# First stage of a gated scan: statistics in two halves, PSUM copies and the gate's factor on ScalarE, spans written out

### What is the reference?

```python
def _layernorm(x, axis=-1, eps=1e-05): ...

def _L0_attn_ref(x, decay, Wr, br, Wg, bg, Wo, bo, ln_w, ln_b):   # x: (4, 2048, 256)
    decay_factor = sigmoid(decay)
    one_minus = 1.0 - decay_factor
    z = sigmoid(einsum('bld,ed->ble', x, Wg) + bg)
    def step(h, inp):
        x_t, z_t = inp
        error = x_t - (h @ Wr.T + br)
        h_new = decay_factor * h + one_minus * (z_t * error)
        return (h_new, h_new)
    ...                       # scan over time, layer norm of y, projection by Wo

x = x + _L0_attn_ref(_layernorm(x), ...)
x = x + _L0_ffn_ref(_layernorm(x), ...)   # attention with 16 heads, 8 experts, top 2
```

### What does the change do?

The statistics are taken in two halves of 32 tiles. After the first half and eight tiles more, VectorE forms the first half's inverse root and starts on the spans; the remaining 24 tiles are taken six at a time in the first four spans, the second half's variance in span 4 and its inverse root in span 6. ScalarE takes the square root of the second half after span 2. ScalarE copies both halves of the transposed features out of PSUM in one instruction, and multiplies `gain` by `away`. VectorE forms `drive` three spans behind. All spans are written out instead of looped.

```diff
--- before.py
+++ after.py
@@ -84,18 +84,6 @@
     own.add(nc.vector.tensor_tensor(s["rstd"][:, 0:n], s["a"][:, 0:n], s["d"][:, 0:n], ALU.mult))
 
 
-def over_spans(eng, body):
-
-
-    for u in range(2):
-        body(u, u, u == 0, False, False)
-    with eng.Fori(1, SPANS // 2 - 1) as i:
-        for u in range(2):
-            body(i * 2 + u, u, False, False, False)
-    for u in range(2):
-        body(SPANS - 2 + u, u, False, u == 1, True)
-
-
 def normalise_and_gate(nc, k, gate):
 
 
@@ -111,15 +99,18 @@
         PT = TILES // PARTS
         x_in = [sem(f"x_in{c}") for c in range(PARTS)]
         const_in, stats_own, var_ready, root_ready = sem("const_in"), sem("stats_own"), sem("var_ready"), sem("root_ready")
-        decay_ready = sem("decay_ready")
-        xn_ready, xnT_psum, xnT_ready, z_psum, z_ready, drive_own, xnT_act = (
-            sem("xn_ready"), sem("xnT_psum"), sem("xnT_ready"), sem("z_psum"), sem("z_ready"), sem("drive_own"), sem("xnT_act"))
+        decay_ready, away_ready = sem("decay_ready"), sem("away_ready")
+        xn_ready, xnT_psum, xnT_ready, z_psum, z_ready, gain_ready = (
+            sem("xn_ready"), sem("xnT_psum"), sem("xnT_ready"), sem("z_psum"), sem("z_ready"), sem("gain_ready"))
         sums = sb("sums", [P, TILES, 6])
         s = {n: sb(f"st_{n}", [P, TILES]) for n in ("a", "b", "c", "d", "e", "mean", "var", "root", "rstd")}
         xn = sb("xn", [P, 2, 4, D])
         wg = sb("wg", [P, DH, D])
         xnT_ps = ps("xnT_ps", [P, 2, DH, SPAN])
         z_ps = ps("z_ps", [P, 2, DH, SPAN])
+        HT = TILES // 2
+        half = lambda h: {n: a[:, h * HT:(h + 1) * HT] for n, a in s.items()}
+        at = lambda g: slice(g * SPAN, (g + 1) * SPAN)
         block = ctx.enter_context(nc.Block())
 
         @block.sync
@@ -139,109 +130,110 @@
         def _(vec):
             own = Steps(stats_own)
 
-            for c in range(PARTS):
-                vec.wait_ge(x_in[c], 32)
-                for t in range(c * PT, (c + 1) * PT):
+            def sum_tiles(tiles):
+
+                for t in tiles:
+                    if t % PT == 0:
+                        vec.wait_ge(x_in[t // PT], 32)
                     own.add(nc.vector.bn_stats(sums[:, t, :], X[:, t, :]))
-            statistics(nc, vec, own, s, sums, lambda ins: ins.then_inc(var_ready, 1), TILES)
-
+
+            def spread_of(h):
+
+                statistics(nc, vec, own, half(h), sums[:, h * HT:(h + 1) * HT, :], lambda ins: ins.then_inc(var_ready, 1), HT)
+
+            def inverse_of(h):
+
+                vec.wait_ge(root_ready, h + 1)
+                inverse_root(nc, vec, own, half(h), HT)
+                own.wait(vec)
+
+            def normalised(g):
+
+                if g >= 2:
+                    vec.wait_ge(xnT_psum, g - 1)
+                for j in range(4):
+                    t = 4 * g + j
+                    ins = nc.vector.tensor_scalar(xn[:, g % 2, j, :], X[:, t, :], s["mean"][:, t:t + 1], s["rstd"][:, t:t + 1],
+                                                  ALU.subtract, ALU.mult)
+                ins.then_inc(xn_ready, 1)
+
+            def driven(g):
+
+                vec.wait_ge(gain_ready, DH * (g + 1))
+                for m in range(DH):
+                    nc.vector.scalar_tensor_tensor(out=drive[:, m, at(g)], in0=drive[:, m, at(g)], scalar=vec_in[:, V_BR + m:V_BR + m + 1],
+                                                   in1=gain[:, m, at(g)], op0=ALU.subtract, op1=ALU.mult)
+
+            sum_tiles(range(0, HT))
+            spread_of(0)
+            sum_tiles(range(HT, HT + 8))
             vec.wait_ge(decay_ready, 1)
-            own.add(nc.vector.tensor_scalar(k["away"][:], k["keep"][:], -1.0, 1.0, ALU.mult, ALU.add))
-            vec.wait_ge(root_ready, 1)
-            inverse_root(nc, vec, own, s, TILES)
-            own.wait(vec)
-
-            def normalised(g, u):
-
-                for j in range(4):
-                    ins = nc.vector.tensor_scalar(xn[:, u, j, :], X[:, bass.ds(g * 4 + j, 1), :].rearrange("p o d -> p (o d)"),
-                                                  s["mean"][:, bass.ds(g * 4 + j, 1)],
-                                                  s["rstd"][:, bass.ds(g * 4 + j, 1)], ALU.subtract, ALU.mult)
-                ins.then_inc(xn_ready, 1)
-
-            def second_half(g, u):
-
-                vec.wait_ge(xnT_psum, g + 1)
-                nc.vector.tensor_copy(drive[:, 1, bass.ds(g * SPAN, SPAN)], xnT_ps[:, u, 1, :]).then_inc(xnT_ready, 1)
-
-            def gain_and_drive(mine, g):
-
-                vec.wait_ge(z_ready, 2 * g + 6)
-                for m in range(DH):
-                    mine.add(nc.vector.tensor_scalar(gain[:, m, bass.ds(g * SPAN, SPAN)], gain[:, m, bass.ds(g * SPAN, SPAN)],
-                                                     k["away"][:, m:m + 1], None, ALU.mult))
-                mine.wait(vec)
-                for m in range(DH):
-                    mine.add(nc.vector.scalar_tensor_tensor(
-                        out=drive[:, m, bass.ds(g * SPAN, SPAN)], in0=drive[:, m, bass.ds(g * SPAN, SPAN)],
-                        scalar=vec_in[:, V_BR + m:V_BR + m + 1], in1=gain[:, m, bass.ds(g * SPAN, SPAN)],
-                        op0=ALU.subtract, op1=ALU.mult))
-
-            def body(g, u, is_first, is_last, ends):
-                if not is_last:
-                    second_half(g + 1, 1 - u)
-                if not ends:
-                    normalised(g + 2, u)
-                if not is_first:
-                    gain_and_drive(Steps(drive_own, g * 4 - 4), g - 1)
-
-            for u in range(2):
-                normalised(u, u)
-            second_half(0, 0)
-            over_spans(vec, body)
-            gain_and_drive(Steps(drive_own, SPANS * 4 - 4), SPANS - 1)
+            nc.vector.tensor_scalar(k["away"][:], k["keep"][:], -1.0, 1.0, ALU.mult, ALU.add).then_inc(away_ready, 1)
+            inverse_of(0)
+            for g in range(SPANS):
+                normalised(g)
+                if g < 4:
+                    sum_tiles(range(HT + 8 + 6 * g, HT + 14 + 6 * g))
+                if g == 4:
+                    spread_of(1)
+                if g == 6:
+                    inverse_of(1)
+                if g >= 3:
+                    driven(g - 3)
+            for g in range(SPANS - 3, SPANS):
+                driven(g)
 
         @block.scalar
         def _(act):
-
-            act.sem_inc(z_ready, 4)
-            act.wait_ge(var_ready, 1)
-            nc.scalar.activation(s["root"][:], s["var"][:], ACT.Sqrt).then_inc(root_ready, 1)
+            def root_of(h):
+                act.wait_ge(var_ready, h + 1)
+                nc.scalar.activation(half(h)["root"], half(h)["var"], ACT.Sqrt).then_inc(root_ready, 1)
+
+            def copied(g):
+                act.wait_ge(xnT_psum, g + 1)
+                nc.scalar.activation(drive[:, :, at(g)], xnT_ps[:, g % 2, :, :], ACT.Identity).then_inc(xnT_ready, 1)
+
+            root_of(0)
             act.wait_ge(const_in, 48)
             nc.scalar.activation(k["keep"][:], vec_in[:, V_DECAY:V_DECAY + DH], ACT.Sigmoid).then_inc(decay_ready, 1)
-
-            def first_half(g, u):
-                act.wait_ge(xnT_psum, g + 1)
-                nc.scalar.activation(drive[:, 0, bass.ds(g * SPAN, SPAN)], xnT_ps[:, u, 0, :], ACT.Identity).then_inc(xnT_act, 1)
-
-            def body(g, u, is_first, is_last, ends):
-                if not is_last:
-                    first_half(g + 1, 1 - u)
+            act.wait_ge(away_ready, 1)
+            copied(0)
+            for g in range(SPANS):
+                if g + 1 < SPANS:
+                    copied(g + 1)
                 for m in range(DH):
-                    act.wait_ge(z_psum, 2 * g + m + 1)
-                    nc.scalar.activation(gain[:, m, bass.ds(g * SPAN, SPAN)], z_ps[:, u, m, :], ACT.Sigmoid,
+                    act.wait_ge(z_psum, DH * g + m + 1)
+                    nc.scalar.activation(gain[:, m, at(g)], z_ps[:, g % 2, m, :], ACT.Sigmoid,
                                          bias=vec_in[:, V_BG + m:V_BG + m + 1]).then_inc(z_ready, 1)
-
-            first_half(0, 0)
-            over_spans(act, body)
+                for m in range(DH):
+                    act.wait_ge(z_ready, DH * g + m + 1)
+                    nc.scalar.activation(gain[:, m, at(g)], gain[:, m, at(g)], ACT.Copy, scale=k["away"][:, m:m + 1]).then_inc(gain_ready, 1)
+                if g == 2:
+                    root_of(1)
 
         @block.tensor
         def _(pe):
-            def turn(g, u):
+            def turn(g):
 
                 pe.wait_ge(xn_ready, g + 1)
                 for m in range(DH):
                     for j in range(4):
-                        ins = nc.tensor.transpose(xnT_ps[:, u, m, j * P:(j + 1) * P],
-                                                  xn[:, u, j, m * P:(m + 1) * P], k["ident"][:])
```

(22 more changed lines are left out.)

### What did one profiled run look like?

The page is one execution under the profiler, slowest core; times in us unless marked ns, Lnnn a source line. Parts: engine busy times, 40 slices in busy tenths (PEclk is TensorE's granted clock), DMA queues, the critical chain, the costliest instruction groups (busy, mean ns, idle before and its releaser), DMA issues.

```text
span 2843.0 us, 49735 instructions
## 1 busy us (share of the span) xinstructions
PE 2669.4 (94%) x17696; PEld 1300.3 (46%) x17696; DVE 1172.0 (41%) x2469; ACT 2349.6 (83%) x3176; POOL 325.3 (11%) x564
## 2 busy tenths in 40 slices
PE   4888896699999999999999999999999999999999
PEld 2577785453333334533333345333333453333333
DVE  7877778662222223622222236222222362232222
ACT  2577874169999998699999986999999869999998
POOL 0277782400000000100000001000000010000000
PEclk9999998899999999999999999999999999999999
DMA  3000002680404001914040008140400081404000
GB/s 123 4 0 0 0 0 89 230 205 17 57 1 72 1 9 35 233 21 57 1 72 1 8 32 232 25 57 1 72 1 8 24 240 25 57 1 57 1 9 23
DMA packets 78293, 149.51 MB, mean 53 GB/s; under 512 B 9816, under 2 KB 39768, under 8 KB 73368
## 3 DMA queue, kind: packets, MB, share of 16 engines
q1 hardware_dynamic: 78104, 146.96, 23.0%
HBM read 95.35 MB, written 51.45 MB: 52 GB/s over the span
## 4 chain that ended last, share of the span: by engine, by line
PE 76%; DVE 3%; ACT 1%; issue 1%; DMA 0%; DVEq 0%; ACTq 0%
PE att_pv_ps L1045 33%; PE att_s_ps L1034 24%; PE att_x_ps L1066 14%; PE pr_q_ps L766 2%; PE att_x_ps L1054 1%; PE pr_v_ps L775 1%; DVE pr_piece L875 1%; DVE pr_peaks L877 0%; ACT att_probs L1101 0%; PE pr_xT_ps L747 0%; ACT pr_piece L806 0%; DMA pieces<-pr_piece 0%; DVE xt L832 0%; PE pr_xT_ps L762 0%; ACT xt L791 0%
## 5 line engine op out<-in xcount | busy, mean ns | idle before, releaser
L1101 ACT ACTIVATE att_probs<-att_s_ps 128x1024 f32<-128x1024 f32 x2048 | 1939.2, 1031 | 139.4 <-PE att_s_ps L1034 84.8
L1045 PE MATMUL att_pv_ps<-att_probs,values 128*17 128x512 f32 x8192 | 984.8, 598 | 0.0
L1034 PE MATMUL att_s_ps<-qst,kst 50*128 50x512 f32 x4096 | 737.7, 443 | 4.3 <-ACT att_probs L1101 3.1
L1139 DVE TENSOR_TENSOR att_biased<-att_x_ps,att_bpair 128x512 f32<-128x512 f32 x256 | 177.0, 692 | 1130.7 <-PE att_x_ps L1066 1115.1
L1034 PEld LDWEIGHTS att_s_ps<-qst,kst 50*128 50x128 f32 x4096 | 327.8, 185 | 652.7 <-ACT att_probs L1101 612.7
L1066 PE MATMUL att_x_ps<-att_wp,xt 128*128 128x512 f32 x1536 | 425.9, 412 | 0.0
L1045 PEld LDWEIGHTS att_pv_ps<-att_probs,values 128*17 128x17 f32 x8192 | 187.4, 96 | 484.7 <-issue 296.9
L1066 PEld LDWEIGHTS att_x_ps<-att_wp,xt 128*128 128x128 f32 x1536 | 268.7, 188 | 113.7 <-issue 69.3
L328 PE MATMUL sweep_pred<-state,wr 128*128 128x128 f32 x2048 | 271.1, 287 | 49.7 <-DVE state L313 31.1
L328 PEld LDWEIGHTS sweep_pred<-state,wr 128*128 128x128 f32 x2048 | 247.3, 197 | 74.2 <-DVE state L313 53.9
L360 POOL TENSOR_TENSOR sweep_free<-sweep_kept,drive 128x128 f32<-128x128 f32 x512 | 248.9, 513 | 180.5 <-ACT sweep_kept L336 179.4
(11 more groups left out here) (139 smaller groups left out, 1120.8 us busy)
## 6 DMA issues: line engine op xcount, KB each, us to landing
pieces<-pr_piece SPq DMA_DIRECT2D x64, 512.0 KB, 4.0
qst<-pieces SPq DMA_DIRECT2D x72, 256.0 KB
kst<-pieces SPq DMA_DIRECT2D x72, 256.0 KB
xy<-in_x SPq DMA_DIRECT2D x16, 512.0 KB, 7.6
proj_x<-in_x SPq DMA_DIRECT2D x16, 512.0 KB, 4.0
x<-proj_x SPq DMA_DIRECT2D x16, 512.0 KB, 2.9
acc<-x SPq DMA_DIRECT2D x16, 512.0 KB, 5.5
att_wpair<-in_wexp SPq DMA_DIRECT2D x16, 512.0 KB, 24.7
```

The costliest lines, as they stand in the source:

```text
L1034: ins = nc.tensor.matmul(s_ps[:, u % BANKS, h, :], kst[rows, g % 2, pair, kt * P:(kt + 1) * P], qst[rows, g % 2, pair, it * SPAN:(it + 1) ...
L1045: ins = nc.tensor.matmul(pv_ps[32 * h:32 * h + VC, :], values[:, kt, g * GH + h, :], probs[:, (2 * key + h // 2) % SLOTS_OF_PROBS, h % 2, ...
L1101: nc.scalar.activation(probs[:, u % SLOTS_OF_PROBS, :, :], s_ps[:, u % BANKS, :, :], ACT.Exp, scale=HD ** -0.5).then_inc(a["exp_done"].sem, 1)
L1139: nc.vector.tensor_tensor(biased[:], x_ps[:], bpair[:, g % 2, :], ALU.add).then_inc(a["x_taken"].sem, 1)
```

### How long did it take before?

| | value |
|---|---|
| time, median of 3 runs | 2844.57 us (2838.91 to 2845.8) |
| profiled execution's own time / its span | 2844.99 us / 2843.0 us |
| TensorE busy | 2669.4 us (94%) |
| ScalarE busy | 2349.6 us (83%) |
| VectorE busy | 1172.0 us (41%) |
| GpSimd busy | 325.3 us (11%) |
| first gate matmul starts | 40.03 us |
| last `drive` operation ends (110.15 + 1.41) | 111.56 us |

### What happened to the run time?

The edit hardly moved the run time (-0.21%).

The changed kernel takes 2839.16 us (median of 12 runs, 2834.94 to 2841.23) beside 2843.98 us for the kernel before, run with it. The ratio is 0.9979, with a 95% interval of 0.9969 to 0.9988: about 6.0 us faster by the ratio, between 3.4 and 8.8 (the two medians lie 4.8 us apart). That is a real gain, smaller than 0.3%.

The account below looks back on a forecast made before the run. VectorE was taken to bound the kernel up to 35.06 us, then TensorE at 4.30 us a span. The sum 8.0 - 0.4 - 0.7 = 6.9 us off 2844.6 gave 2837.7 us, range 2833.5 to 2843.5.

Parts of the forecast that it names:

- VectorE sets the start: First stage up to 35.06 us: VectorE bounds; normalising after 40 tiles instead of 64 leaves 8.0 us at the first gate matmul.
- The three terms: Stage start: 8.2 us of 24 tiles and a 1.84 us wait leave the path; 2.0 us of six tiles come in.
- TensorE sets the pace after that: Sixteen spans after the start: TensorE is busy throughout, 4.30 us a span, and keeps the pace after the change.
- ScalarE's new load: Each span: wide copy 1.03 us, two sigmoids of 0.69, two scaled copies of 0.60 to 0.70; 3.6 to 3.8 us, under 4.30.
- The strongest way to the other side: Spans: ScalarE's waits for its own results lift its span to 5.3 us, giving 2853.7 us; slower had chance 0.04.
- The square root's table between two sigmoids: ScalarE in the spans: loading the square root's table costs up to 1 us, 0.7 in the sum.
- The end of the stage: Stage end: about 0.4 us lost, as two scaled copies replace VectorE's 0.88 us.
- That the later stages do not change: Everything behind the first stage: no change in time, so the stage's 6.9 us is the whole gain.

### Why was the prediction right, and which of its terms were off?

**The main cause.** The kernel is 0.21% faster (0.25% when run again) because the first stage's chain starts about 9 us earlier and nothing in the stage gives that back. Net of the arrival of the data the stage took 91.5 and 91.7 us in two executions, and 100.6 and 99.6 us in two of the kernel before; most of the difference within a pair is the first span's eight gate matmuls, and without them it is 86.9 us against 95.9, 9.0 us. The whole of the 9 us needs both parts of the change. With ScalarE's new work and the statistics whole, the stage was 100.5 us, as before, and the kernel not faster (ratio 1.0026). With the statistics in halves and VectorE keeping its copies and the gate's factor, the stage was 96.5 us, 4.1 us shorter than before (5.8 us without those eight matmuls), and the kernel not faster either (1.0004). That is shown for the stage; the whole times of these two kernels hold a loss of some 5 and 7 us that no trace explains, so they do not price the parts. Written-out spans are no part of the gain: with a hardware loop over spans 8 to 13 on TensorE and VectorE the changed kernel had the ratio 0.9974, written out 0.9975.

**VectorE sets the start.** The prediction said that 24 tiles at 0.34 us (8.2 us) and a wait of 1.84 us leave the path, and 2.0 us of statistics come between the first and the second normalised span: 8.0 us. Measured, the first gate matmul starts 10.52 us earlier (29.51 after 40.03), of which 1.23 is the earlier arrival of the data in that execution; 9.3 us are the change's. The three terms were right: the wait of 1.84 us is gone, and the second span's `xn` is ready 4.64 us after the first one starts instead of 2.67. Left out were two small ones. The small operations on a half are shorter: 2.42 us (17.93 to 23.06 us, less the eight tiles' 2.71) instead of 3.17 (30.05 to 35.06, less the wait of 1.84), so 0.75 us. And TensorE's first two groups of transposes, 3.65 us in one piece before, now run apart, the first in the shadow of VectorE (24.59 to 26.53): the gate matmul follows the second `xn` after 1.81 us instead of 2.30.

**TensorE sets the pace after that.** Right: the step is 4.31 us in both traces, and TensorE is busy for 60.5 of 60.5 us. That TensorE keeps the pace carries the gain, and it does so only as long as neither helper is late. With the copies and the factor left on VectorE, which then was busy 69.61 of 76.6 us, TensorE waited for `xn` in three steps, of 4.90, 5.26 and 5.18 us, where the last late tiles and the second half's small operations came on top; behind them the step was 4.31 us again.

**ScalarE's new load.** Estimated at 3.6 to 3.8 us a span; the groups of the changed kernel from 22 to 102 us give 1.01 + 2 x 0.69 + 2 x 0.66 (a pair of scaled copies spans 1.32 us) = 3.7 us:

```profile
L206 ACT ACTIVATE gain<-z_ps,vec 128x512 f32<-128x512 f32 x32 | 21.7, 687 | 13.7 <-PE z_ps L234 13.7
L210 ACT ACTIVATE gain<-gain,away 128x512 f32<-128x512 f32 x32 | 21.1, 710 | 0.0
...
L194 ACT ACTIVATE drive<-xnT_ps 128x1024 f32<-128x1024 f32 x16 | 16.2, 1012 | 7.8 <-PE xnT_ps L221 7.8
```

The strongest way to the other side, a ScalarE span of 5.3 us through its waits for its own results, did not come about: no idle time stands before the scaled copies (0.0).

**The square root's table between two sigmoids.** Priced at up to 1 us and at 0.7 in the sum; it cost nothing. The changed kernel's timeline around it (L190 is the square root, L206 the sigmoid, L210 the scaled copy, L194 the copy out of PSUM):

```profile
43.40 1.32 ACT L210 ACTIVATE gain<-gain,away 128x512 f32<-128x512 f32 x2
...
44.73 1.28 ACT L190 ACT_TABLE_LOAD   x1
...
46.03 0.23 ACT L190 ACTIVATE st_root<-st_var 128x32 f32<-128x32 f32 x1
...
46.16 1.01 ACT L194 ACTIVATE drive<-xnT_ps 128x1024 f32<-128x1024 f32 x1
46.92 1.04 PE L221 MATMUL xnT_ps<-ident,xn 128*128 128x128 f32 x8
47.19 1.28 ACT L206 ACT_TABLE_LOAD   x1
...
47.79 3.60 PE L234 MATMUL z_ps<-drive,wg 128*128 128x512 f32 x8
...
48.48 1.27 ACT L206 ACTIVATE gain<-z_ps,vec 128x512 f32<-128x512 f32 x2
```

Two loads and the root take 2.8 us of ScalarE, which has 0.6 us to spare in a span and falls behind. But the copy that the matmul at 47.79 us needs was done at 47.17, and the next one (50.86 to 51.88) still came ahead of the matmul at 52.10. The two buffers of PSUM carried the delay, and TensorE lost nothing. The Trainium skill (ScalarE: Activation LUTs, What ACT_TABLE_LOAD costs) gives about 1283 ns for the load and 1380 ns for a drain, 2.66 us for each switch. The load is the same here (1.28 us), but the root starts 0.02 us behind it and the load 0.01 us behind the copies before it, so that in this place a switch took 1.28 us, and of a drain the trace shows nothing.

**The end of the stage.** 0.4 us longer was predicted, 0.31 measured: from the end of the last matmul to the end of the last `drive` operation 3.40 us (97.91 to 101.31) instead of 3.09 (108.47 to 111.56).

**Where the sum went wrong.** The forecast was 2837.7 us, a gain of 6.9 us; 2839.16 us was measured. The terms of the stage add up to 9.0 us measured against 6.9 predicted: 1.3 too little at the start, 0.7 too much for the table, 0.1 at the end. That the later stages do not change was the other term, and in the traces it did not hold: the changed kernel lost 0.93 us on the way into the sweeps (its weights `wr` landed after 3.6 us instead of 2.6) and 2.0 us in the sweeps, and 0.8 behind them, 3.7 together. The three are about as large as the differences between executions of one kernel. The kernel before spent 2406.0 us behind the sweeps in one execution and 2409.9 in another, the changed one 2406.8 and 2415.8. So the predicted gain of 6.9 us, inside the measured 3.4 to 8.8, came close partly by luck: a stage gain that was put 2.1 us too small stood beside a later loss that was left out. Whether a part of that loss belongs to the change stays open. The way into the sweeps took 4.4 and 4.2 us in the two executions of the changed kernel and 3.4 to 3.8 us in all others, its looped form among them. The first sweep took 81.5 us in both executions of the changed kernel, and 81.5 and 81.7 us in the two kernels with one part of the change; it took 78.2 us in both of the kernel before and in its written-out form, but 78.1 us also in the looped form of the change, which has the same ratio. The sweeps together took 323.9 and 321.8 us against 321.9 and 321.0.

**Still open.** The kernel with whole statistics was 0.26% slower (interval 0.15 to 0.38%) and the kernel before with its spans written out 0.14% (0.04 to 0.23%), both with the stage at its old length. No trace places that loss in the stage, and no run separated its cause. Where executions part behind the sweeps can be seen, though. Counted from the matmul of the test, two executions were about 9.7 us behind the first one of the kernel before at the end: the one with whole statistics and the second one of the changed kernel. They lost 3.4 and 2.7 us of this between 27 and 107 us, where the scan's output is projected and GpSimd waits for rows of x: 28.0 and 27.5 us in all, 24.1 to 25.8 in the six others. By 190 us they were 5.2 to 5.3 us behind, and then the matmuls of the attention kept step within 0.3 us up to 690 us, in all eight. The second execution of the changed kernel lost another 3.8 us between 705 and 712 us, and the looped form of the change 3.4 us there. So the times move in a few short stretches, and what moves them was not tested. They move enough that of a gain of 9 us in the stage only "3 to 10 us in the whole" can be said.

### What carries over to other kernels?

A prologue that reduces over all of the data before a pipelined stage can be cut in two: start the stage on the first half and put the rest in the slack of the pipeline. It pays in full only if the engine that does the rest has slack in every step, so move other work off it, and check that the engine that takes this work stays under the pacing engine's step (3.7 us of 4.3 here); one part of such a change alone can be worth nothing (relieving VectorE: 0 us of the stage) and the other only part of the gain (the halves: 4.1 of 9.0 us, or 5.8 with the first span's matmuls set aside). For a gain of a few tenths of a per cent judge the changed stage by its own marks, net of the arrival of its data and of its slow first matmuls, and the whole by interleaved runs, since one profiled execution moved by up to 9 us in parts that were the same code.

### What did the runs show of the hardware?

The arrival of the second of eight parts of x varied from 9.53 to 11.66 us between executions, and the whole stage shifts with it. The scaled copy of 128x512 from SBUF on ScalarE took 0.71 us, more than the sigmoid of the same size from PSUM with 0.69; the Trainium skill (ScalarE: Activation LUTs, What ACT_TABLE_LOAD costs) says that an activation takes one element per cycle and lane for every function and gives about 280 ns + 0.833 ns per column for one whose bias is a pointer operand. By that, 512 columns are an estimated 0.71 us: the sigmoid, which has such a bias, stays 0.02 us under it, and the scaled copy, whose pointer operand is its scale, is at it.

TensorE's first matmuls of the stage went at half the later pace in every trace while the granted clock read 1.00: in the changed kernel weight loads of 0.34 us at 30.37 and 31.22 us, then of 0.19 us, 0.43 us apart, from 31.84 us on. The first span's eight gate matmuls took 3.74 to 6.47 us in the eight executions, those of a later span 3.60. A reading of 1.00 at the start of a trace was therefore no proof of the full pace.

The two groups of lanes in the sweeps fall into different rhythms: a sweep of the same 32 steps took 78.25, 82.38 and 77.71 us one after the other in the kernel before. Early in the first sweep a step took 2.28 us in the kernel before and 2.39 us in the changed one, with the same operations in each. The clock granted to TensorE at the start of the sweeps was 0.50 in all traces, that is 1.2 of 2.4 GHz, behind 7.5 to 8.8 us without a matmul, and full again after 3.4 to 4.7 us of matmuls; the moment of that rise does not explain the rhythm, since the kernel before had a first sweep of 78.2 us with an early rise and with a late one.
